# Graph attention on one core: a quarter of the per-block weighting multiply is made by GpSimd instead of VectorE

**Profiler page.** The page is one execution under the profiler, slowest core; times in us unless marked ns, Lnnn a source line. Parts: engine busy times, 40 slices in busy tenths (PEclk is TensorE's granted clock), DMA queues, the critical chain, the costliest instruction groups (busy, mean ns, idle before and its releaser), DMA issues.

```text
span 1526.7 us, 49859 instructions
## 1 busy us (share of the span) xinstructions
PE 1339.4 (88%) x22570; PEld 980.0 (64%) x22570; DVE 970.0 (64%) x1417; ACT 636.7 (42%) x1150; POOL 205.8 (13%) x177
## 2 busy tenths in 40 slices
PE   3969999997699999999999798864988888888896
PEld 3968999996544454445445788863666666666664
DVE  5479999999410010000111788879999999989993
ACT  3226665665200000001112000005887777888786
POOL 2521112110000000000000000014332222221000
PEclk9999999999899999999999799995999999999998
DMA  6627888866889879959893476730000000000000
GB/s 218 223 86 198 248 227 247 237 186 168 241 294 383 291 264 354 303 179 392 302 354 127 116 221 195 210 94 17 17 14 14 14 16 14 14 14 10 17 14 25
DMA packets 214639, 250.30 MB, mean 164 GB/s; under 512 B 43578, under 2 KB 146487, under 8 KB 214294
## 3 DMA queue, kind: packets, MB, share of 16 engines
q1 hardware_dynamic: 210422, 236.52, 47.8%
q0 software_dynamic: 4000, 10.54, 2.3%
HBM read 197.88 MB, written 49.14 MB: 162 GB/s over the span
## 4 chain that ended last, share of the span: by engine, by line
PE 53%; DVE 19%; DVEq 12%; DMA 8%; issue 3%; SPq 3%; ACT 2%; POOL 0%; ACTq 0%; POOLq 0%
PE banks L714 25%; PE banks L641 8%; DVE Lq L1373 6%; DVEq L1355 5%; PE banks L609 4%; PE banks L783 4%; PE banks L794 3%; DVEq L1334 3%; PE banks L599 3%; PE banks L751 3%; DMA drow<-in_dst,rowi 2%; DMA lob<-slp 2%; DMA hib<-slp 2%; DVE sel L1321 2%; SPq L305 1%
## 5 line engine op out<-in xcount | busy, mean ns | idle before, releaser
L1043 ACT COPY Att<-banks 128x800 f32<-128x800 f32 x400 | 319.2, 831 | 98.7 <-PE banks L783 97.4
L783 PE MATMUL banks<-Hx,Lq 64*128 64x100 f16 x6400 | 220.3, 213 | 66.6 <-DVE Hx L1382 64.0
L783 PEld LDWEIGHTS banks<-Hx,Lq 64*128 64x128 f16 x6400 | 163.6, 98 | 140.8 <-DVE Hx L1382 74.4
L794 PE MATMUL banks<-Att,xa 128*32 128x128 f32 x5000 | 214.8, 288 | 0.0
L1382 DVE TENSOR_TENSOR Hx<-Hq,wdup 128x3328 f16<-128x3328 f16 x100 | 194.2, 1984 | 3.7
L641 PE MATMUL banks<-L,Hw 128*52 128x128 bf16 x4800 | 169.7, 226 | 30.1 <-DVE Hw L1208 17.0
L641 PEld LDWEIGHTS banks<-L,Hw 128*52 128x52 bf16 x4800 | 146.1, 109 | 39.8 <-DVE Hw L1208 18.2
L925 ACT COPY rows<-banks 116x512 f32<-116x512 f32 x200 | 117.3, 588 | 128.6 <-PE banks L641 82.5
L751 PE MATMUL banks<-Tp,lob 128*128 128x100 bf16 x2418 | 149.8, 208 | 16.5 <-DVE sel L1321 13.8
L751 PEld LDWEIGHTS banks<-Tp,lob 128*128 128x128 bf16 x2418 | 145.0, 98 | 20.4 <-DVE sel L1321 11.5
L1208 DVE TENSOR_TENSOR Hw<-Hh,dupw 64x2496 bf16<-64x2496 bf16 x100 | 145.3, 1453 | 11.8 <-PE banks L641 8.9
(11 more groups left out here) (174 smaller groups left out, 1356.8 us busy)
## 6 DMA issues: line engine op xcount, KB each, us to landing
pieces<-adj SPq DMA_DIRECT2D x90, 1280.0 KB, 8.4
adj<-rows SPq DMA_DIRECT2D x100, 416.0 KB
lob<-slp SPq DMA_DIRECT2D x26, 992.0 KB, 6.3
ea<-in_edge_attr SPq DMA_DIRECT2D x25, 992.0 KB, 9.0
hib<-slp SPq DMA_DIRECT2D x78, 64.0 KB, 4.8
pieces<-adj SPq DMA_DIRECT2D x15, 320.0 KB, 3.1
lh_d<-dup SPq DMA_DIRECT2D x25, 64.0 KB, 4.6
lhd<-lh_d SPq DMA_DIRECT2D x25, 64.0 KB, 1.8
```

The lines of the kernel that those rows point to most:

```text
L783: m = pe.matmul(bank[i % 3 * 2 + d][:, v * H * NB:(v + 1) * H * NB].rearrange("p (h i) -> p h i", h=H), Lq[n % 2][rows, pp, :], Hx[n % 2][ ...
L794: m = pe.matmul(bank[7][h * HD:(h + 1) * HD, 0:P], xa[:, i, h * HD:(h + 1) * HD], Att[j % 2][:, h * NB + i, :], start=(i == 0), stop=(i == ...
L1043: m = act.copy(o, banks[:, i2:i2 + 2, 0:4 * H * NB].rearrange("p d (q i) -> p d i q", q=4))
```

**Old kernel.**

| | before |
|---|---|
| median of three runs | 1530.3 us |
| span of the profiled execution | 1526.7 us |
| TensorE matmul busy, whole span | 1339.4 us (88%) |
| VectorE busy, whole span | 970.0 us (64%) |
| ScalarE busy, whole span | 636.7 us (42%) |
| GpSimd busy, whole span | 205.8 us (13%) |
| VectorE busy from 1080 to 1180 us | 93.27 of 100 us |
| the 100 products `Hx` (VectorE) | 194.2 us |
| the 50 `Lq` (VectorE) | 115.1 us |
| the 400 evacuations `Att` (ScalarE) | 319.2 us |

**Task.**

```python
# N = 3125 nodes of 128 features, E = 103125 edges sorted by dst, H = 4 heads of 32
h = (x @ W_node.T).reshape(N, H, HD)
e = (edge_attr @ W_edge.T).reshape(E, H, HD)
att = jnp.sum(jnp.concatenate([h[src], h[tgt], e], -1) * a, axis=-1)
att = jnp.where(att > 0, att, 0.2 * att)
m = jnp.maximum(jax.ops.segment_max(att, tgt, num_segments=N), 0.0)
ex = jnp.exp(att - m[tgt])
denom = segment_sum(ex, tgt) + (E - deg)[:, None] * jnp.exp(-m)
w = ex / denom[tgt]
h_prime = segment_sum(w[:, :, None] * h[src], tgt)
out = layernorm(x + h_prime.reshape(N, H * HD))
```

**Change tried.** Of the four products of a block, the one of the second half and the low part (`Hx[1][:, 1]`) is made by GpSimd, in a new function `weighted_low`. It waits until `Hq` and `wdup` of the block are there and TensorE has done the second half of the block before. VectorE makes one product for the second half instead of two. TensorE waits for the new semaphore `hx_pool` ahead of the second half's sets, and those who write `Hq` and `wdup` again wait for it too. On GpSimd's queue the product of block j-5 stands behind the logits of block j-2.

```diff
+            def weighted_low(j):
+
+                n, us = 2 * j + 1, slice(HP, U)
+                pool.wait_ge(s["hq_ready"], j + 1)
+                pool.wait_ge(s["wdup_sb"], j + 1)
+                if j >= 1:
+                    pool.wait_ge(s["set_ps"], 8 * (n - 1))
+                pool.tensor_tensor(Hx[n % 2][:, 1, :, :, :].rearrange("p u h (n k) -> p u h n k", k=2),
+                                   beside(Hq[:, j % 2, us, :], H), inside(wdup[:, j % 2, 1, us, :, :]), ALU.mult).then_inc(s["hx_pool"], 1)
+
             def attention():
                 pool.wait_ge(s["z_out"], 16 * (NH + 1))
-                for j in range(NB + 2):
-                    if j >= 2:
+                for j in range(NB + 5):
+                    if 2 <= j < NB + 2:
                         logits_of(j - 2)
+                    if j >= 5:
+                        weighted_low(j - 5)
...
                 if q % 8 == 0:
                     pe.wait_ge(s["hx_ready"], n + 1)
+                if q == 8:
+                    pe.wait_ge(s["hx_pool"], j + 1)
...
                 if j >= 2:
                     act.wait_ge(s["hx_ready"], 2 * (j - 1))
+                    act.wait_ge(s["hx_pool"], j - 1)
...
                 if hf == 0:
+                    if j >= 2:
+                        dve.wait_ge(s["hx_pool"], j - 1)
                     dve.tensor_tensor(Hq[:, j % 2, :, :].rearrange("p u (n k) -> p u n k", k=2), pair_hi, spread(lhd[:, j % 3, 1, :, :], HIP // 2),
                                       ALU.is_equal)
                 dve.drain()
                 if hf == 0:
+                    dve.sem_inc(s["hq_ready"], 1)
                     dve.wait_ge(s["wdup_sb"], j + 1)
-                for k in range(2):
+                for k in range(2 - hf):
                     m = dve.tensor_tensor(Hx[n % 2][:, k, :, :, :].rearrange("p u h (n k) -> p u h n k", k=2),
                                           beside(Hq[:, j % 2, us, :], H), inside(wdup[:, j % 2, k, us, :, :]), ALU.mult)
```

More of the change, by code:

```diff
@@ L195, in build @@
             bc0 bc1 bc2 bc3 bh0 bh1 bh2 bh3 lt_ready p4_ps p4_sb  z_ready z_out z_pad pad_out
-            zr0 zr1 zr2 lhd0 lhd1 lhd2 lg_step lg_ready s1_sb e_sb zhi_sb zlo_sb q_ps wdup_sb hx_ready set_ps set_sb pr_ps oT_sb t_ps fin_sb y_sb outs scale_sb
+            zr0 zr1 zr2 lhd0 lhd1 lhd2 lg_step lg_ready s1_sb e_sb zhi_sb zlo_sb q_ps wdup_sb hq_ready hx_ready hx_pool set_ps set_sb pr_ps oT_sb t_ps fin_sb y_sb outs scale_sb
             g_init g_ld g_zeroed g_x0 g_keys g_bc g_in0 g_in1 g_in2 g_in3 g_in4 g_armed g_msgs g_arg g_ex g_tot g_news g_out
@@ L471, in _, with beside, inside @@
                                    pattern=[[-32 * sign, 4], [0, H], [0, NB]], channel_multiplier=sign).then_inc(s["lane_set"], 1)
+            def beside(a, n):
+                return a.rearrange("p u (o n k) -> p u o n k", o=1, k=2).broadcast_to([a.shape[0], HP, n, HIP // 2, 2])
+            def inside(a):
+                return a.rearrange("p u q (o k) -> p u q o k", o=1).broadcast_to([a.shape[0], HP, a.shape[2], HIP // 2, 2])
             pool.wait_ge(s["rowi_ready"], 1)
```

**Outcome.** The edit cost 6.4% of the run time.

The changed kernel takes 1627.89 us (median of four runs, 1623.28 to 1630.07) against 1529.47 us before: slower by 98 us, ratio 1.0639 with a 95% interval of 1.0616 to 1.0662.

What follows compares the result with a forecast made beforehand. VectorE was taken to bound the attention stage: 16.2 us per block plus 7 for GpSimd's product and about 0.5 for alignment, 23.7 us, 5.6 more. Over 25 blocks that is 140 us; likeliest 1672 us, range 1622 to 1745.

Steps and rivals of the forecast that it cites:

- What bounds the stage: Attention stage: VectorE is the bound, busy 93% from 1080 to 1180 us, 18.1 us or a little more per block.
- the gain of taking one product off it: VectorE's queue in the attention stage: one product of 1.89 us less per block, at most 47 us in all.
- The cause of the loss: Attention blocks: GpSimd's product and VectorE exclude each other, so VectorE is held about 7 us per block.
- TensorE's wait for the product: TensorE's second half waits for GpSimd's product, which starts after the half before is consumed; may add a little, no size.
- The size of the GpSimd product: GpSimd's new product: 13 times a 256-element addition's 0.46 to 0.70 us, so 6.0 to 9.1 us, taken as 7.
- worse alignment of the two engines: VectorE's block in the attention stage: about 0.5 us more per block for worse alignment.
- Less clock for TensorE: TensorE in the attention stage: waiting more, it may be granted less clock than 0.97; no time given.

**Why the prediction was right in direction, and where its size was off.**

**What bounds the stage: right.** The prediction took VectorE as the bound of the attention stage and set the gain of taking one product off it at 1.89 us per block, at most 47 us; its sum uses the whole of that. With GpSimd's product left out and all waits kept, the kernel took 1494.0 against 1530.4 us: 36 us, 11 us under the term. Two things in that kernel's trace can account for it, and no run separates them. TensorE is 94% busy between 1080 and 1180 us, and VectorE waited for it 20.3 us ahead of one operation between 1080 and 1480 us, 6.7 us before. And two of VectorE's small operations, beside GpSimd's additions, took 0.6 us per block more than before.

**The cause of the loss: right.** The prediction said that GpSimd's product would hold VectorE up for as long as it runs. This is the main cause of the measured 98 us: VectorE, which bounds the stage, stands for some 5.4 us in each block, and gets back less than 1.9 us for it. With the product made on the side, for nobody, and all four products still on VectorE, the kernel took 1667.6 us in one run, 138 us over the kernel before. The changed kernel against the one with the product left out says the same: 1627.9 - 1494.0 = 134 us, 5.4 us for each of 25 blocks; the product lasts 5.75 us at its shortest. The profile of the changed kernel shows the same on single lines: VectorE operations of 256 elements, 0.42 us before, took 5.98 and 5.99 us and ended 0.28 us after the GpSimd product. Over the window from 1080 to 1480 us the five operations in whose place the product falls took 5.4 us per block more than before, which is the same price read from the trace alone. The prediction did not say which operations are held: a reduce between them kept its 0.42 us beside the product, so the exclusion is not of every operation.

The Trainium skill's page "SBUF — State Buffer", section "Who interferes with whom", says that a VectorE instruction with two SBUF inputs contends with a GpSimd instruction that reads SBUF, and not with one that only writes it. By that rule the multiply must hold the two operations on `am` and a fill must not, and the traces agree: 5.5 us and more beside the product, 0.42 us beside a fill of 2.87 us.

**TensorE's wait for the product: rightly kept small.** TensorE's second half waits for GpSimd's product. The prediction said that this may add a little. TensorE's list of waits between 1080 and 1480 us has 79.6 us for VectorE and nothing for GpSimd. A second buffer, with which the product starts earlier, left the time at 1621.4 us, which its interval does not tell from the changed kernel's 1627.9. The wait had room to hide: in the block at 1247 us the product starts when TensorE enters the first half and is over 5.8 us later, at 1253.0 us, while VectorE's own product for the second half ends at 1261.1 us.

**The size of the GpSimd product: the step that failed.** The forecast was 1672 us, 142 us of loss, and 98 us came, inside the stated range of 1622 to 1745 us but near its lower end. The step was to take a GpSimd addition of 256 elements, which the prediction read as 0.46 us of VectorE held at the least and 0.70 us of duration at the most, times 13, the ratio of the elements; of the resulting 6.0 to 9.1 us it took 7. The product lasts 5.75 us, under the lower end. A run with half the product (1664 elements) measured 2.97 us, so the price is 1.67 ns per element plus 0.18 us, and scaling by 13 multiplied the fixed part too; the small operations are float32 and the product float16, which the runs did not separate. Another 0.5 us per block, 12 us in all, was added for worse alignment of the two engines. No such cost was left over: 5.4 us per block is even less than the product's duration. The forecast was 44 us too high. The price of the product makes (7 - 5.4) x 25, some 41 us of that, of which 31 us are its duration and the rest that it cost a little less than it lasts; the added half microsecond makes 12 us; and 1 to 2 us are there because the terms add up to 140 us and not 142. The gain, taken as 47 us where 36 came, worked the other way by 11 us, so by luck the time came out nearer to the forecast than the price of the product did.

**Less clock for TensorE: seen, with no price shown.** The prediction said that TensorE, waiting more, may be granted less clock. The granted clock, a mean of stretches at full speed (2.4 GHz) and at half of it (1.2 GHz), fell from 0.97 to 0.90 of full speed between 1080 and 1180 us, while TensorE's busy share fell from 89 to 81%, and it was 1.00 at 94% busy with the product left out. The two groups of attention matmuls took 27 us longer over the whole stage (220.3 to 232.8 and 214.8 to 229.4 us). TensorE was waiting for VectorE at the same time. How much of the 27 us reached the end was not measured. The trace speaks for little: VectorE was without an instruction for 26.5 us between 1080 and 1480 us, against 31.2 us before, so it did not wait more for the slower TensorE.

**What to carry to other kernels.**

In a stage that VectorE bounds, before work is moved from it to GpSimd, look in the trace for a GpSimd operation that overlaps a VectorE one: if each comes out longer by the other's duration, the two take turns, and the move gains only if GpSimd is the faster one. Here it took 5.75 us for 1.89 us of VectorE's work, so handing over a share loses in proportion: a half cost 47 us, the whole 98. Price the new operation from two sizes, not from one small one. Do not count on a better place in the queue: with the earlier start the stall moved from the small operations to VectorE's own products and kept its 5.6 us. A VectorE reduce was not held, so a queue of such operations may behave otherwise; that was not tried.

**What the runs showed of the hardware that was not expected.**

A GpSimd fill, which reads nothing, also held VectorE up, but other operations: `TENSOR_SCALAR` on 128x4 float32 took 2.68 us in place of 0.16 us and ended with the fill, while the two-input operations on `am` and a reduce took 0.42 us beside it. So the fills, put in the product's place for the same 5.8 us, were no neutral stand-in for it, and with them the kernel still took 1581.0 us. The Trainium skill's page "SBUF — State Buffer", section "Who interferes with whom", lists `tensor_scalar` among the operations that can enter a two-port mode and then contend with GpSimd, and says that `tensor_reduce` never contends on trn2. The trace agrees in both durations, 2.68 and 0.42 us; in which mode the `TENSOR_SCALAR` ran no trace here shows.

VectorE's standing time is booked as the duration of the operation that stands and not as idle time: VectorE was 94% busy between 1080 and 1180 us with 101 instructions, and 93% busy with 128 before.
